# Attention denominators inverted in compact form, and products and key mask moved from GpSimd to VectorE

**Profile.** How to read it: one execution, slowest core, us unless ns; L and a number is a source line. 1 busy time by engine, 2 the same in 40 slices (tenths; PEclk the granted TensorE clock), 3 DMA queues, 4 the chain that set the end, 5 groups by cost and what they waited for, 6 DMA issues and landing times.

```text
span 1732.4 us, 22349 instructions
## 1 busy us (share of the span) xinstructions
PE 1391.6 (80%) x6940; PEld 981.7 (57%) x6941; DVE 804.1 (46%) x2066; ACT 651.2 (38%) x1283; POOL 393.9 (23%) x567
## 2 busy tenths in 40 slices
PE   4788888889988888898999357665518999999990
PEld 3455555555554555555554147554416888888880
DVE  3564454445454355554652157845472333333335
ACT  2124445434444344354555213222243333333333
POOL 2101111102121011011111144454461222222224
PEclk9678899879989789998999766566558999999995
DMA  5924125621434441256320254320151111111118
GB/s 173 188 55 99 32 79 98 129 72 31 86 80 88 90 98 19 79 98 123 49 50 25 73 156 121 112 94 25 52 186 53 49 49 52 52 49 49 52 40 294
DMA packets 96316, 147.11 MB, mean 85 GB/s; under 512 B 15504, under 2 KB 50320, under 8 KB 96080
## 3 DMA queue, kind: packets, MB, share of 16 engines
q1 hardware_dynamic: 83632, 120.71, 29.6%
q0 software_dynamic: 6864, 20.01, 3.3%
q10 hardware_dynamic: 5744, 5.43, 1.0%
HBM read 77.62 MB, written 49.36 MB: 73 GB/s over the span
## 4 chain that ended last, share of the span: by engine, by line
PE 62%; DVE 14%; DMA 6%; POOL 5%; ACT 4%; issue 4%; SPq 3%; ACTq 0%; DVEq 0%; POOLq 0%
PE ps L1075 12%; PE ps L879 9%; PE ps L791 9%; PE ps L863 9%; PE ps L1062 7%; PE ps L864 6%; PE ps L758 4%; DMA kas<-kbs_rs 4%; DVE ps L1304 4%; DVE den L1364 3%; POOL xs L535 2%; ACT pT L1137 2%; PE ps L1083 2%; SPq L612 1%; PE ps L1045 1%
## 5 line engine op out<-in xcount | busy, mean ns | idle before, releaser
L1304 DVE CUSTOM_DVE_ANT_0 ps<-ps,tri_w 128x896 f32<-128x896 f32 (+7 forms) x512 | 379.9, 781 | 384.1 <-PE ps L791 382.5
L1137 ACT ACTIVATE pT<-ps 128x512 f32<-128x512 f32 (+3 forms) x768 | 361.8, 491 | 501.5 <-PE ps L864 497.1
L863 PE MATMUL ps<-qs,kas 97*128 97x512 f32 (+2 forms) x768 | 315.9, 414 | 26.0 <-ACT pT L1137 24.0
L791 PE MATMUL ps<-kas,qs 96*128 96x512 f32 (+2 forms) x768 | 244.7, 405 | 67.1 <-DMA kas<-kbs_rs 21.5
L484 POOL TENSOR_SCALAR_AFFINE_SELECT pT<-pT 128x256 f32<-128x256 f32 x256 | 109.7, 428 | 763.2 <-ACT pT L1137 763.1
L864 PE MATMUL ps<-qs,kbs_rs 96*128 96x512 f32 (+2 forms) x768 | 279.5, 365 | 0.0
L863 PEld LDWEIGHTS ps<-qs,kas 97*128 97x128 f32 x768 | 152.4, 198 | 195.0 <-ACT pT L1137 96.5
L791 PEld LDWEIGHTS ps<-kas,qs 96*128 96x128 f32 x768 | 147.0, 215 | 118.1 <-DVE nmax L1304 27.9
L879 PE MATMUL ps<-pT,vaug 128*17 128x512 f32 (+3 forms) x1536 | 171.9, 572 | 0.3 <-POOL pT L484 0.3
L864 PEld LDWEIGHTS ps<-qs,kbs_rs 96*128 96x128 f32 x768 | 155.1, 202 | 6.6
L1062 PE MATMUL ps<-w2s,hidT 128*128 x576 | 136.1, 379 | 0.8 <-ACT hidT L1247 0.8
(11 more groups left out here) (184 smaller groups left out, 1744.2 us busy)
## 6 DMA issues: line engine op xcount, KB each, us to landing
xb<-xs SPq DMA_DIRECT2D x72, 129.0 KB, 2.1
scr_q<-stg SPq DMA_DIRECT2D x16, 512.0 KB, 2.9
scr_k<-stg SPq DMA_DIRECT2D x16, 512.0 KB, 4.7
qs<-scr_q SPq DMA_DIRECT2D x64, 128.0 KB, 3.5
kas<-scr_k SPq DMA_DIRECT2D x64, 128.0 KB, 4.4
qs<-kbs_rs SPq DMA_DIRECT2D x32, 256.0 KB, 5.6
kas<-kbs_rs SPq DMA_DIRECT2D x32, 256.0 KB, 6.7
kbs_rs<-scr_k SPq DMA_DIRECT2D x64, 128.0 KB, 5.5
```

Source lines behind the costliest of these rows:

```text
L791: ins = pe.matmul(ps[:, slot + bank, 0:n_k], qs[0:KROWS, G % 2, h, i * P:(i + 1) * P], kas[0:KROWS, G % 2, h, k0:k0 + n_k], start=True, st ...
L863: pe.matmul(o, kas[:, G % 2, h, j * P:(j + 1) * P], qs[:, G % 2, h, w0:q1], start=True, stop=False)
L1137: act.activation(pT[:, U % DEEP_P, h, 0:q1 - q0], ps[:, 4 + n % 2, q0 - w0:q1 - w0], ACT.Exp, scale=ATT_SCALE).then_inc(s_exp, 1)
L1304: ins = dve.tensor_tensor_reduce(own_scores, own_scores, tri_w[:, T - n_k:T], 1.0, CAUSAL, ALU.add, ALU.max, col)
```

**Timings so far.**

- median of 3 runs: 1734.54 us (1734.32 to 1734.67)
- the profiled execution: 1734.5 us
- its span in the profile: 1732.4 us
- busy: TensorE (PE): 1391.6 us, 80%
- busy: VectorE (DVE): 804.1 us, 46%
- busy: ScalarE (ACT): 651.2 us, 38%
- busy: GpSimd (POOL): 393.9 us, 23%
- DMA: 147.11 MB, mean 85 GB/s

**Task.**

```python
def reference(x, ctx, mask, ...):                       # 4 batches x 1024 tokens x 256
    x = layernorm(x + attention(x))                     # 16 heads of 16, rotary part of 32, causal softmax, @ W_o
    x = layernorm(x + cross_attention(x, ctx, mask))    # 77 context rows; masked scores are set to -1e9
    x = layernorm(x + ffn(x))                           # softmax router, best 2 of 8 experts, silu(x w1) * (x w3) @ w2
    return x

# inside attention
    scores = jnp.where(causal, -jnp.inf, scores)
    w = jax.nn.softmax(scores, axis=-1)                 # its denominators are what the change is about
    attn = jnp.einsum('bhqk,bkhd->bqhd', w, v).reshape(B, T, 256)
    return attn @ W_o
# inside cross_attention
    scores = jnp.where(mask, jnp.float32(-1000000000.0), scores)
    weights = jax.nn.softmax(scores, axis=2)
```

**Modification.** While attention runs, the denominator rows of each group are also saved to `scr_d`, gathered as a tile of 128 partitions by 32 columns, inverted on VectorE and saved to `scr_r`; the second phase then loads inverses, repeated over 16 partitions as the denominators were. The reciprocals of 128 by 1024 are gone. VectorE instead of GpSimd multiplies the head outputs by the inverses and takes the low part. The key mask is no longer turned into two factors on GpSimd; VectorE adds the bias row to the scores and then overwrites the masked ones by a predicated copy. GpSimd's scatter of a half-batch is cut in two, before and behind one of its power operations. The semaphores of the expert weights are merged in pairs.

```diff
--- before.py
+++ after.py
@@ -208,6 +208,7 @@
         ckl = at("ckl", [P, HALF], F32R)
         oT_at = top[0]
         oT = at("oT", [P, 2, T], F32)
+        rd = at("rd", [P, 2, HG * T // P], F32)
         assert top[0] <= 229368
 
 
@@ -239,10 +240,8 @@
         x1T = at("x1T", [P, 2, HALF], F32)
         x2T = at("x2T", [P, 2, HALF], F32)
         sc = at("sc", [P, HB, NS], F32)
-        keep = at("keep", [P, 2, HB, NS], F32)
-        neg = at("neg", [P, 2, HB, NS], F32)
-        mk = at("mk", [P, 2, HB, NS], U8)
-        sc2 = at("brow_kept", [P, HB, NS], F32)
+        hidden_score = at("hidden_score", [P, HB * NS], F32)
+        mk = at("mk", [P, 2, HB * NS], U8)
         px = at("px", [P, HB, NS], F32)
         pxT = at("pxT", [NS, HB, P], F32)
         picks = at("picks", [P, NT, 2], F32)
@@ -273,6 +272,8 @@
         scr_q = nc.dram_tensor("scr_q", [B, 2, D, T], F32)
         scr_k = nc.dram_tensor("scr_k", [B, 2, D, T], F32)
         scr_o = nc.dram_tensor("scr_o", [NGB, P, T], F32)
+        scr_d = nc.dram_tensor("scr_d", [NGB, HG, T], F32)
+        scr_r = nc.dram_tensor("scr_r", [NGB, HG, T], F32)
 
         sums = nc.dram_tensor("sums", [2 * B * T + 2 * E * P, D], F32)
         xs = nc.dram_tensor("xs", [ROWS, W_ROW], F32)
@@ -345,9 +346,11 @@
         s_oT, s_oTs = sem("heads_out_copied"), [sem("even_heads_out_saved"), sem("odd_heads_out_saved")]
 
         s_ar, s_den = [[sem(f"{n}_loaded{p}") for p in range(2)] for n in ("heads_out", "denominators")]
-        s_rec, s_att, s_atth, s_attl = sem("denominators_inverted"), sem("attn_normed"), sem("attn_high"), sem("attn_low")
+        s_att, s_atth, s_attl = sem("attn_normed"), sem("attn_high"), sem("attn_low")
         s_xr, s_mk = [[sem(f"{n}_loaded{p}") for p in range(2)] for n in ("residual", "mask")]
-        s_kp = sem("mask_factors_ready")
+        s_ds, s_dl, s_rd, s_rds = [[sem(f"{n}{p}") for p in range(2)] for n in (
+            "sums_saved", "sums_gathered", "sums_inverted", "inverses_saved")]
+        s_hs = sem("hidden_score_set")
         s_o, s_n1, s_n2 = sem("attn_out_ready"), sem("x1_ready"), sem("x2_ready")
         s_ve, s_pow, s_nb = [[sem(f"{n}{k}_ready") for k in (1, 2)] for n in ("var", "rstd", "shift")]
         s_turn, s_turned = sem("rows_turned"), sem("turned_copied")
@@ -359,7 +362,7 @@
         s_x2b, s_meta, s_oh, s_cnt = sem("second_rows_copied"), sem("gates_placed"), sem("onehots_ready"), sem("counts_ready")
         s_held = sem("pool_waits_met")
         s_cr, s_slot = sem("counts_read"), sem("slots_ready")
-        s_dve, s_mask = sem("dve_step"), sem("mask_step")
+        s_dve = sem("dve_step")
 
 
         DEEP = 4
@@ -399,7 +402,7 @@
         s_rstep = sem("block_list_step")
         s_took, s_own = sem("counts_whole"), sem("owners_ready")
         s_pad = sem("fillings_placed")
-        s_wst, s_wsh, s_wsl = [sem(f"w13_loaded{n}") for n in range(2 * E)], sem("w13_high"), sem("w_expert_low")
+        s_wst, s_wsh, s_wsl = [sem(f"w13_loaded{e}") for e in range(E)], sem("w13_high"), sem("w_expert_low")
         s_w2 = sem("w2_loaded")
         s_xb = [sem(f"block_rows{d}") for d in range(DEEP)]
         s_xt, s_xh, s_xl = sem("blockT_ready"), sem("blockT_high"), sem("blockT_low")
@@ -496,66 +499,36 @@
                             zero(G, u)
 
 
-                def mask_factors(H):
-
-                    p = H % 2
-                    if H >= 2:
-                        pool.wait_ge(s_sh, H - 1)
-                    pool.wait_ge(s_mk[p], 16 * (H // 2 + 1))
-                    pool.tensor_scalar(keep[:, p, :, :], mk[:, p, :, :], -1.0, 1.0, ALU.mult, ALU.add).then_inc(s_mask, 1)
-                    pool.wait_ge(s_mask, 3 * H + 1)
-                    pool.tensor_tensor(sc2[:, :, :], keep[:, p, :, :], brow[:, H // 2:H // 2 + 1, :].to_broadcast([P, HB, NS]),
-                                       ALU.mult).then_inc(s_mask, 1)
-                    pool.wait_ge(s_mask, 3 * H + 2)
-                    pool.tensor_scalar(neg[:, p, :, :], mk[:, p, :, :], MASKED, None, ALU.mult).then_inc(s_mask, 1)
-                    pool.wait_ge(s_mask, 3 * H + 3)
-                    pool.tensor_tensor(neg[:, p, :, :], neg[:, p, :, :], sc2[:, :, :], ALU.add).then_inc(s_kp, 1)
-
-                def normalise(H):
-                    pool.wait_ge(s_rec, H + 1)
-                    pool.tensor_tensor(ar[:, H % 2, :, :], ar[:, H % 2, :, :], den[:, H % 2, :, :], ALU.mult).then_inc(s_att, 1)
-
-                def att_low(H):
-                    pool.wait_ge(s_atth, H + 1)
-                    pool.tensor_tensor(attl[:, :, :], ar[:, H % 2, :, :], atth[:, :, :].bitcast(F32),
-                                       ALU.subtract).then_inc(s_attl, 1)
-
                 def power(k, H):
                     pool.wait_ge(s_ve[k], H + 1)
                     pool.tensor_tensor(rstd[:, k, H % 2, :], ve[:, k, H % 2, :], nhalf[:, 0:HB], ALU.pow).then_inc(s_pow[k], 1)
 
-                def scatter(b, hf):
-                    if hf == 0:
+                def scatter(b, tiles):
+                    if tiles[0] == 0:
                         pool.wait_ge(s_meta, b * 2 + 2)
                         pool.wait_ge(s_x2b, b + 1)
                         pool.wait_ge(s_slot, b * 2 + 2)
                         hold(b)
-                    for t in range(hf * HB, (hf + 1) * HB):
+                    for t in tiles:
                         for k, rows in enumerate((x2, x2b)):
                             pool.indirect_dma_start(
                                 out=xs[:, :], out_offset=bass.IndirectOffsetOnAxis(slots[:, b % 2, k, t:t + 1], 0),
                                 in_=rows[:, b % 2, t, :], in_offset=None).then_inc(s_sc, 16)
 
-                for H in range(2):
-                    normalise(H)
-                    att_low(H)
-                    mask_factors(H)
-                    if H == 0:
-                        power(0, 0)
+                pool.wait_ge(s_pv, NGB * N_PV)
+                pool.memset(hidden_score[:, :], MASKED).then_inc(s_hs, 1)
+                power(0, 0)
                 for H in range(NH2 + 1):
+                    b, t0 = (H - 3) // 2, (H - 3) % 2 * HB
                     if H >= 1:
                         power(1, H - 1)
+                    if H >= 3:
+                        scatter(b, range(t0, t0 + 2))
                     if H + 1 < NH2:
                         power(0, H + 1)
-                    if H + 2 < NH2:
-                        normalise(H + 2)
-                        att_low(H + 2)
-                        mask_factors(H + 2)
                     if H >= 3:
-                        scatter((H - 3) // 2, (H - 3) % 2)
-                scatter(B - 1, 0)
-                scatter(B - 1, 1)
-
+                        scatter(b, range(t0 + 2, t0 + HB))
+                scatter(B - 1, range(NT))
 
 
                 def send(n, d, uses):
@@ -630,6 +603,17 @@
                 def save_heads_out(G):
                     sp.wait_ge(s_oT, G + 1)
                     sp.dma_start(scr_o[G], oT[:, G % 2, :]).then_inc(s_oTs[G % 2], 16)
+                    sp.dma_start(scr_d[G], oT[HD:P:32, G % 2, :]).then_inc(s_ds[G % 2], 16)
+
+                def gather_sums(G):
+                    sp.wait_ge(s_ds[G % 2], (G // 2 + 1) * 16)
+                    if G >= 2:
+                        sp.wait_ge(s_rds[G % 2], G // 2 * 16)
+                    sp.dma_start(rd[:, G % 2, :], scr_d[G].rearrange("h (s n) -> (h s) n", n=HG * T // P)).then_inc(s_dl[G % 2], 16)
+
+                def save_inverses(G):
+                    sp.wait_ge(s_rd[G % 2], G // 2 + 1)
+                    sp.dma_start(scr_r[G].rearrange("h (s n) -> (h s) n", n=HG * T // P), rd[:, G % 2, :]).then_inc(s_rds[G % 2], 16)
 
                 def place_maxima(G):
                     sp.wait_ge(s_s1r, item("t", G, 0))
@@ -639,6 +623,8 @@
                     b, g = divmod(G, NG)
                     if G >= 1:
                         save_heads_out(G - 1)
+                    if G >= 2:
+                        save_inverses(G - 2)
                     if g == 0 and b + 1 < B:
                         load_x(b + 1, 1)
                     for k, (name, b1, h) in SAVE_AT[G]:
@@ -654,6 +640,8 @@
                             save_parts(name, b1, h)
                     if g == 1 and b + 2 < B:
                         load_x(b + 2, 0)
+                    if G >= 1:
+                        gather_sums(G - 1)
                     if G + 1 < NGB:
                         place_maxima(G + 1)
                     sp.wait_ge(s_s2, (G + 1) * N_S2)
@@ -676,12 +664,13 @@
                 for G in range(NGB):
                     scores_period(G)
                 save_heads_out(NGB - 1)
+                save_inverses(NGB - 2)
 
 
                 def load_out(H):
 
                     b, cols, p = H // 2, slice(H % 2 * HALF, (H % 2 + 1) * HALF), H % 2
-                    for s in s_oTs:
+                    for s in s_oTs + s_rds:
```

(54 more changed lines are left out.)

**Effect.** The kernel now needs 2.8% less time.

The kernel after takes 1685.58 us (median of 4 runs, 1679.16 to 1691.5) against 1734.43 us before: ratio 0.9721, 95% interval 0.9679 to 0.9762. The profiled execution is the fastest of the four, 1679.16 us with a span of 1677.4 us, so the trace shows 55.0 us less span where the medians differ by 48.85 us.

A forecast was written before the change was run, and what follows sets the result against it. The second phase was taken as bound by a chain through all engines, none busy throughout. Gains of 10, 24 and 22 us less 3 us in attention give net 53 us: 1682 us, range 1660 to 1704 us.

The forecast's parts named there:

- The start: Start of the second phase: first statistics no longer wait for the second half's denominators and a reciprocal behind them; 10 us.
- Half-batches without scatters: Second phase: reciprocal and product shrink to about 3.3 us, TensorE's queue takes over; 4 us in each half-batch.
- Half-batches with scatters: Second phase: mask work and products gone, scatter cut around the powers, so VectorE waits less; 22 us over four half-batches.
- VectorE stood still from the reciprocal to the landing of the last scatter: Half-batches with scatters, before: GpSimd's powers queued behind scatters; last landing at 1168.09 us, 27 us after the reciprocal began.
- The split scatters: GpSimd's scatter cut around the powers, counted with the mask work and products gone in the 22 us over four half-batches.
- Attention: Attention phase: the new small transfers and compact reciprocals cost perhaps 3 us.
- The prices: VectorE: 0.20 us for a compact reciprocal of 32 columns, at most 1.6 us for a 1024-column product.
- The total: Whole kernel: net gain 53 us, predicted time 1682 us; chances 0.95 faster, 0.02 the same, 0.03 slower.

**Why the prediction was right, and where its steps were off.**

The main cause of the measured 48.85 us is that two chains of the second phase became shorter at once. In half-batches without scatters the 6.55 us reciprocal and GpSimd's 2.35 us product left the chain. In those with scatters GpSimd's program, one instruction after the other, had set the pace, and it lost both what held it up and much of its work. With compact inverses alone the kernel took 26.6 us less, with GpSimd's work moved alone 33.4 us less. Counted in the second phase, these are 33.2 and 40.5 us, together 73.7 us where both at once gave 57.1 us: 16.7 us are gained by either of the two and count once.

**The start, forecast 10 us: right.** Before, the first statistics waited for the second half's denominators and a reciprocal behind them. From the last save of head outputs to the first normalisation it was 40.3 us, after 30.3 us. With compact inverses alone it was 35.1 us, with the products on VectorE too and only the mask work still on GpSimd 30.3 us.

**Half-batches without scatters, forecast 4 us in each of three: right in sum (12 us forecast, 13.9 us measured), uneven.** From half-batch 0 to 1 the forecast counted nothing, and nothing came (18.0 us before, 17.8 us after). From 1 to 2 the step fell from 23.9 to 17.5 us, from 2 to 3 from 23.9 to 18.0 us, from 3 to 4 only from 30.7 to 29.1 us. The forecast treated them alike. In the third, VectorE first makes the router's choice. With its wait for a load removed, that choice waited 5.82 us for ScalarE's exponentials, which stand behind a copy that waits for TensorE. No variant tried, with or without the wide reciprocals, brought this step under 28.4 us.

**Half-batches with scatters, forecast 34 us over four (22 us for the scatters, 4 us each for the reciprocal in three): 33.0 us came, but not split as forecast.** Three of them fell from 103.1 to 72.1 us, the last stretch by 1.9 us. With only GpSimd's work moved and the wide reciprocals left, the three already gained 30.1 of these 31.0 us; with only the inverses compact they gained 18.2 us. So the reciprocal and the scatters had no separate prices, and that 22 and 12 us add up to nearly what came is in part luck. GpSimd in the first one before, in order of time (start, duration, engine, line, operation, and in brackets the wait before it):

```profile
1108.62 1.01 POOL L525 TENSOR_TENSOR rstd<-ve,nhalf 128x4 f32<-128x4 f32 x1 [7.51 <-DVE ve L1383]
1116.46 2.35 POOL L516 TENSOR_TENSOR ar<-ar,den 128x1024 f32<-128x1024 f32 x1 [6.83 <-DVE den L1364]
1119.98 2.35 POOL L520 TENSOR_TENSOR attl<-ar,atth 128x1024 fp32r<-128x1024 f32 x1 [1.17 <-ACT atth L1152]
1122.29 0.46 POOL L505 TENSOR_SCALAR keep<-mk 128x308 f32<-128x308 uint8 x1
...
1126.17 1.13 POOL L535 DMA_INDIRECT xs<-x,slots  x1 [0.18 <-issue]
...
1136.21 1.06 POOL L525 TENSOR_TENSOR rstd<-ve,nhalf 128x4 f32<-128x4 f32 x1
```

GpSimd waited 6.83 us for the reciprocal; the low part, the mask work and eight scatters queued behind the product, and the next power, which VectorE and ScalarE needed, queued behind all of them. The forecast said that VectorE stood still from the reciprocal to the landing of the last scatter, 27 us; in that half-batch it made the router's choice meanwhile, and only the last 10.53 us were a wait for the landing. After, VectorE waits for no scatter's landing. Busy times of the three half-batches, before from reciprocal to reciprocal and after from normalisation to normalisation (in each row: the stretch, its length, busy us of PE, PEld, DVE, ACT and POOL with instructions in brackets, then TensorE's granted clock, the DMA share and GB/s):

```profile
1109.80:1140.60 30.80, 19.14 (x89) 17.22 (x90) 17.27 (x33) 7.04 (x13) 18.07 (x17) 0.64 0.51 162
1140.60:1180.60 40.00, 22.85 (x97) 20.17 (x96) 24.65 (x90) 9.78 (x15) 17.59 (x16) 0.59 0.08 30
1180.60:1211.10 30.50, 21.65 (x95) 19.32 (x95) 15.65 (x33) 7.95 (x13) 17.78 (x17) 0.61 0.10 35
```

```profile
1087.10:1107.70 20.60, 18.37 (x95) 16.51 (x94) 11.16 (x34) 7.94 (x13) 10.63 (x11) 0.71 0.70 245
1107.70:1136.30 28.60, 19.49 (x95) 17.09 (x94) 18.71 (x91) 9.71 (x16) 10.80 (x12) 0.65 0.40 123
1136.30:1159.20 22.90, 20.56 (x96) 18.63 (x96) 10.65 (x33) 7.90 (x15) 9.50 (x11) 0.62 0.14 48
```

GpSimd's 18 us of work look harmless in a half-batch of 31 us. But the chain of waits went from the 6.56 us reciprocal straight to GpSimd and stayed there from its product to its power (1116.46 to 1137.27 us), 20.8 us with a 1.2 us wait for ScalarE and the gaps between scatters. After, in the first and the third the chain runs through TensorE, with only ScalarE's copies between (the second holds a router choice). From the first (start, duration, what):

```profile
1086.75 3.58 PE ps L1004 x16
1090.33 3.61 PE ps L994 x8
1093.94 1.72 PE ps L945 x8
1095.69 1.03 ACT x1T L1170
1096.77 2.01 PE ps L975 x16
```

TensorE is busy for 18.4 of 20.6 us in the first and 20.6 of 22.9 us in the third, so the step is near what TensorE needs at its mean granted clock of 0.71 and 0.62 of full speed there. The three take 72.1 us with everything moved, 72.4 us with the products left on GpSimd, 73.3 us with the mask left there, 73.0 us with the wide reciprocals left on VectorE. Only compact inverses with all of GpSimd's work still there stayed at 84.9 us. That is why no part of the change has a price of its own here: each relief of GpSimd that was tried ends near the same 72 to 74 us. It is not one limit everywhere. In the first of the three the chain still ran through GpSimd where the products were left there (19.9 us), and through the reciprocal where that was left (21.5 us); several chains are about equally long.

**A collision that the forecast did not name.** With compact inverses alone, GpSimd's product starts right behind its power, at the moment when VectorE computes from that power the shift that the normalisation needs. In six of eight half-batches this shift, 0.16 us after the change, took 2.23 to 2.30 us, until the product had ended, and ScalarE's normalisation began only then. The same came with the products alone left on GpSimd, where the stretch from half-batch 0 to 3 took 57.6 us against 53.2 us. The long shifts stand in the chain of waits of the kernel with compact inverses alone, so they are a likely part of why it gave 26.6 us and not more; what they cost by themselves was not measured.

**The split scatters: no gain shown.** The forecast counted them among the reasons. With whole scatters and everything else changed the kernel took 1685.43 us, not told apart from 1685.58 us; the three half-batches took 74.2 us against 72.1 us.

**Attention, forecast 3 us lost to the small transfers: not shown.** The last save of head outputs came at 973.3 us before and 974.5 us after. In a variant without any of the new transfers it came at 980.2 us, in others with them between 976.9 and 985.2 us. That spread is larger than the term.

**The prices.** A 1024-column product on VectorE took 1.23 us (forecast at most 1.6 us) against 2.35 us on GpSimd, and a compact reciprocal 0.35 us (forecast 0.20 us by proportion). From 32 to 1024 columns the reciprocal goes from 0.353 to 6.553 us: 6.25 ns a column and about 0.15 us besides (an estimate from these two sizes). The Trainium skill ("GPSIMD Engine Reference", 3.1 Elementwise — side-by-side cycle accounting) gives a ratio of 1.96 for a two-input addition of 2048 columns on the two engines; the trace agrees, with 2.35 to 1.23, or 1.9.

**The total.** 53 us were forecast net. The trace shows 57.1 us less in the second phase and 1.2 us more in attention; the medians differ by 48.85 us, and the profiled execution was the fastest of runs that spread over 12 us. Where the slower ones spent more is not shown, as none of them left a trace; across the variants, the end of attention alone varied by over 10 us.

**What to carry to other kernels.**

Follow an in-order engine round by round: its waits, gaps and work from one instruction to the same one in the next round. Any engine's round is as long as the step. What tells that it sets the pace is that little of the round is waiting for others and that the chain of waits stays on it, and this can be so at a busy share of 60%. Look for an instruction in its program that waits long ahead of work that needs no waiting, as scatters behind a product behind a reciprocal. Do not add up what two reliefs of the same round are worth, and test a wait on the chain of waits before counting on it: VectorE's wait of 5.85 us for a load was removed here, and the step took 28.7 us instead of 29.1 us, as another path was as long.

**What the runs showed of the hardware.**

Some VectorE instructions on four columns, 0.17 us otherwise, lasted until a wide GpSimd product beside them had ended. Two rows from before, in order of time, the second VectorE's variance step ahead of a power:

```profile
1041.61 2.35 POOL L520 TENSOR_TENSOR attl<-ar,atth 128x1024 fp32r<-128x1024 f32 x1 [1.17 <-ACT atth L1152]
1041.70 2.28 DVE L1383 TENSOR_SCALAR ve<-mv 128x4 f32<-128x4 f32 x1
```

Both end at about 1043.97 us. Before, such variance instructions took between 0.170 and 2.283 us; after, without wide products on GpSimd, none of 16 took more than 0.171 us. With the products alone put back on GpSimd the longest took 1.581 us, with the mask work alone 0.219 us. The Trainium skill ("SBUF — State Buffer", SBUF: two separate sides) says that VectorE, in some forms of its instructions, and GpSimd share a pair of ports under an exclusive lock, held for a whole instruction; the trace agrees, with 2.28 us against 0.17 us.
